# Attention and feed-forward layer on eight cores: where the first bias is added to the residual

## What was changed

The pieces go from 32 to 12: one in each of heads 0 to 11, with one buffer for the piece and one for its slice of the bias, both fetched by SyncE behind the reciprocals of the head before, and added at step 14. These 12 pieces are the rows of tiles 0 to 2. Tiles 3 to 7 are read from the input itself in the output projection, and GpSimd issues for each a transfer that accumulates the first bias, broadcast over the rows, onto the buffer. VectorE waits for that transfer instead of the load. The load of the second bias for tiles 6 and 7 moves behind the last accumulation of the normalised tiles.

```diff
-ROUND_OF_PIECE = {7 + i: i for i in range(14)}
-HEAD_PIECES = {(0, tc): 14 + i for i, tc in enumerate((4, 5, 7, 8, 10, 11, 13, 14, 15))}
-HEAD_PIECES.update({(1 + i // 3, (4, 8, 14)[i % 3]): 23 + i for i in range(9)})
...
             def load_piece(i):
-                if i >= 2:
-                    e.wait_ge(s_xbo[i % 2], 16 * (i // 2))
-                e.dma_start(out=xpiece[i % 2], in_=xn[half(i // 4, 128), half(i % 4, 512)],
-                            ).then_inc(s_xp[i % 2], 16)
+                e.dma_start(out=xpiece[0], in_=xn[half(i // 4, 128), half(i % 4, 512)],
+                            ).then_inc(s_xp, 16)
+                e.dma_start(out=xpiece[1], in_=bor[:, half(i % 4, 512)].to_broadcast([128, 512]),
+                            ).then_inc(s_bq, 16)
...
-            e.dma_start(out=bo_bc[:], in_=bor.to_broadcast([128, 2048]),
-                        ).then_inc(s_bo, 16)
...
-                if r + 1 in ROUND_OF_PIECE:
-                    load_piece(ROUND_OF_PIECE[r + 1])
-                if r in ROUND_OF_PIECE:
-                    store_piece(ROUND_OF_PIECE[r])
...
-                for i in pieces_of(h):
-                    if i < 31:
-                        load_piece(i + 1)
-                    store_piece(i)
+                if 0 < h < 13:
+                    store_piece(h - 1)
+                if h < 12:
+                    if h > 0:
+                        e.wait_ge(s_xbo, 16 * h)
+                    load_piece(h)
...
-            e.dma_start(out=b2v, in_=b2r.to_broadcast([128, 2048])).then_inc(s_b2, 16)
             for s in range(8):
                 if s + 3 < 8:
                     e.wait_ge(d_x1bf, s + 1)
                     e.wait_ge(s_x1w[s % 3], 16 * (s // 3 + 1))
                     e.dma_start(out=xb[s % 3],
-                                in_=xbo_scr[(s + 3) * 128:(s + 4) * 128, :],
+                                in_=xn[(s + 3) * 128:(s + 4) * 128, :],
                                 ).then_inc(s_xb[s % 3], 16)
+            e.wait_ge(s_x1w[2], 32)
+            e.dma_start(out=bias_rows, in_=b2r.to_broadcast([128, 2048])).then_inc(s_b2, 16)
...
+            def add_bias(s):
+                e.wait_ge(s_xb[s % 3], 16 * (s // 3 + 1))
+                e.dma_start(out=xb[s % 3], in_=bor.to_broadcast([128, 2048]), accum_op=ALU.add,
+                            max_dma_last_dim=8192).then_inc(s_xa[s % 3], 16)
             e.wait_ge(s_b2w, 96)
             for s in range(6):
                 e.wait_ge(a_x1, s + 1)
                 e.dma_start(out=x1_scr[half(s, 128), :], in_=xb[s % 3], accum_op=ALU.add,
                             max_dma_last_dim=8192).then_inc(s_x1w[s % 3], 16)
+                if s > 0:
+                    add_bias(s + 2)
...
             def add_bo(i):
-                v.wait_ge(s_xp[i % 2], 16 * (i // 2 + 1))
-                v.tensor_add(xpiece[i % 2], xpiece[i % 2],
-                             bo_bc[:, half(i % 4, 512)]).then_inc(d_xbo, 1)
+                v.wait_ge(s_xp, 16 * (i + 1))
+                v.wait_ge(s_bq, 16 * (i + 1))
+                v.tensor_add(xpiece[0], xpiece[0], xpiece[1]).then_inc(d_xbo, 1)
...
-                if r in ROUND_OF_PIECE:
-                    if r == 7:
-                        v.wait_ge(s_bo, 16)
-                    add_bo(ROUND_OF_PIECE[r])
...
-                    if (h, tc) in HEAD_PIECES:
-                        add_bo(HEAD_PIECES[h, tc])
+                    if h < 12 and tc == 14:
+                        add_bo(h)
...
-                v.wait_ge(s_xb[s % 3], 16 * (s // 3 + 1))
+                if s < 3:
+                    v.wait_ge(s_xb[s], 16)
+                else:
+                    v.wait_ge(s_xa[s % 3], 16 if s < 6 else 32)
```

More of the change, by code:

```diff
@@ L115, in phys @@
     return (n + 1) % 3
-ROUND_OF_PIECE = {7 + i: i for i in range(14)}
 OTHER_X = dict(zip((2, 3, 4, 5, 7, 8, 9, 10), (12, 13, 14, 15, 8, 9, 10, 11)))
-HEAD_PIECES = {(0, tc): 14 + i for i, tc in enumerate((4, 5, 7, 8, 10, 11, 13, 14, 15))}
-HEAD_PIECES.update({(1 + i // 3, (4, 8, 14)[i % 3]): 23 + i for i in range(9)})
-def pieces_of(h):
-    return [HEAD_PIECES[h, tc] for tc in range(16) if (h, tc) in HEAD_PIECES]
 def jobs(h):
@@ L286, in build @@
         x1bf = [H[:, 40960 + i * 2048:40960 + (i + 1) * 2048] for i in range(2)]
-        b2v = H[:, 28672:32768].bitcast(F32)
+        bias_rows = H[:, 28672:32768].bitcast(F32)
         Hf = H[:].bitcast(F32)
@@ L445, in build @@
         s_bias, s_late = sem("s_bias"), sem("s_late")
-        s_bo = sem("s_bo")
         s_b2 = sem("s_b2")
@@ L454, in build @@
         s_x = s_wo = s_x_wo
-        s_xp = [sem("s_xp0"), sem("s_xp1")]
-        s_xbo = [sem("s_xbo0"), sem("s_xbo1")]
+        s_xp, s_bq, s_xbo = sem("s_xp"), sem("s_bq"), sem("s_xbo")
         s_wu = [sem(f"s_wu{i}") for i in range(3)]
@@ L511, in build @@
         g_b2 = sem("g_b2")
+        s_xa = [sem(f"s_xa{i}") for i in range(3)]
         def x_t(c, i):
@@ L552, in store_piece @@
                 e.dma_start(out=xbo_scr[half(i // 4, 128), half(i % 4, 512)],
-                            in_=xpiece[i % 2]).then_inc(s_xbo[i % 2], 16)
+                            in_=xpiece[0]).then_inc(s_xbo, 16)
             e.wait_ge(pe_part, 24)
             e.dma_start(out=b1_sb[:], in_=b1b[:]).then_inc(s_late, 16)
-            e.dma_start(out=bo_bc[:], in_=bor.to_broadcast([128, 2048]),
-                        ).then_inc(s_bo, 16)
             for r in range(NQ):
@@ L572, in _ @@
             store_heads(NQ - 1)
-            load_piece(14)
             for h in range(14):
@@ L594, in _ @@
                                 in_=b2r.to_broadcast([128, 2048])).then_inc(s_b2w, 16)
-                for i in pieces_of(h):
-                    if i < 31:
-                        load_piece(i + 1)
-                    store_piece(i)
-            e.wait_ge(s_xbo[0], 256)
-            e.wait_ge(s_xbo[1], 256)
+                if 0 < h < 13:
[4 more added lines that the diff above has]
+                    load_piece(h)
+            e.wait_ge(s_xbo, 192)
             e.wait_ge(pe_v, 48)
@@ L711, in _ @@
                 load(wslab[2 + g], wvc[8 + g], s_wv[g])
-            e.wait_ge(d_xbo, 32)
-            e.wait_ge(s_xbo[0], 256)
-            e.wait_ge(s_xbo[1], 256)
             for g in range(4):
@@ L763, in add_b2 @@
                 e.wait_ge(a_x1, s + 1)
-                e.tensor_tensor(xb[s % 3], xb[s % 3], b2v, ALU.add).then_inc(g_b2, 1)
+                e.tensor_tensor(xb[s % 3], xb[s % 3], bias_rows, ALU.add).then_inc(g_b2, 1)
+            def add_bias(s):
+                e.wait_ge(s_xb[s % 3], 16 * (s // 3 + 1))
+                e.dma_start(out=xb[s % 3], in_=bor.to_broadcast([128, 2048]), accum_op=ALU.add,
+                            max_dma_last_dim=8192).then_inc(s_xa[s % 3], 16)
             e.wait_ge(s_b2w, 96)
@@ L1424, in _ @@
                             if (hd, c) == (15, 0):
-                                a.wait_ge(s_xbo[0], 256)
-                                a.wait_ge(s_xbo[1], 256)
+                                a.wait_ge(s_xbo, 192)
                             k_out(hd, c)
```

## The program it belongs to

```python
q = (x @ Wq.T + bq) * cos(rot); k = (x @ Wk.T + bk) * sin(rot); v = x @ Wv.T + bv   # per head
attn = softmax(q k^T / sqrt(128) * spiral_weight)
x1 = layernorm(x + (attn @ v) @ Wo.T + bo)
h = gelu(x1 @ proj1.T + proj1_bias)              # exact gelu
out = layernorm(x1 + h @ proj2.T + proj2_bias)
```

## Where the time went without the edit

| what | us |
|---|---|
| time, median of 3 runs | 1734.12 |
| time of the profiled execution | 1733.89 |
| its span on the slowest core (core 1) | 1732.4 |
| spans of all cores | 1723.6 to 1732.4 |
| TensorE busy | 1680.4 (97%) |
| VectorE busy | 1144.7 (66%) |
| ScalarE busy | 757.6 (44%) |
| GpSimd busy | 117.7 (7%) |

### One profiled run, no edit

How to read it: one execution, slowest core, us unless ns; L and a number is a source line. 1 busy time by engine, 2 the same in 40 slices (tenths; PEclk the granted TensorE clock), 3 DMA queues, 4 the chain that set the end, 5 groups by cost and what they waited for, 6 DMA issues and landing times.

```text
span 1732.4 us, 27292 instructions; the slowest of 8 cores (1723.6 to 1732.4 us)
## 1 busy us (share of the span) xinstructions
PE 1680.4 (97%) x9554; PEld 892.3 (52%) x9554; DVE 1144.7 (66%) x1295; ACT 757.6 (44%) x846; POOL 117.7 (7%) x167
## 2 busy tenths in 40 slices
PE   7999999998899999998999999999999999999997
PEld 3444444443334444443444485766758485766743
DVE  0744574457688888668876785756667575756757
ACT  2054454556678888677234322223231322223124
POOL 2000000100000000011001100000000000000000
PEclk9999999999999999999999999999999999999999
DMA  8988978964444341238485544445454545444454
GB/s 133 173 154 163 180 168 175 188 153 128 107 123 121 98 123 62 62 73 195 100 208 144 133 82 90 88 84 93 80 96 75 97 77 94 82 90 88 85 97 194
DMA packets 62474, 205.97 MB, mean 119 GB/s; under 512 B 9172, under 2 KB 9224, under 8 KB 57864
## 3 DMA queue, kind: packets, MB, share of 16 engines
q0 software_dynamic: 32912, 126.92, 42.8%
q1 hardware_dynamic: 29432, 77.32, 13.5%
HBM read 290.65 MB, written 40.48 MB: 191 GB/s over the span
## 4 chain that ended last, share of the span: by engine, by line
PE 83%; DMA 7%; DVE 3%; ACT 2%; issue 2%; DVEq 2%; POOL 0%; ACTq 0%; SPq 0%; POOLq 0%
PE ps L1161 22%; PE ps L1167 20%; PE ps L861 13%; PE ps L795 7%; PE ps L1140 5%; PE ps L991 5%; PE ps L1056 5%; PE ps L1256 3%; DMA H<-wvc 2%; DMA xpieces<-xn 2%; PE ps L786 2%; DVE X L1781 1%; DMA xbo_scr<-xpieces 1%; DMA W<-wvc 1%; ACT X L1407 1%
## 5 line engine op out<-in xcount | busy, mean ns | idle before, releaser
L1407 ACT ACTIVATE X<-ps,neg_b 128x1024 bf16<-128x1024 f32 x256 | 284.7, 1114 | 106.7 <-PE ps L1056 96.5
L1781 DVE TENSOR_TENSOR X<-X 128x1024 f32<-128x1024 f32 x224 | 274.5, 1225 | 81.0 <-ACT X L1407 67.6
L1482 ACT ACTIVATE ps<-ps 128x512 f32<-128x512 f32 x88 | 51.2, 582 | 300.5 <-PE ps L1167 186.7
L991 PE MATMUL ps<-X,H 128*128 128x512 bf16 x512 | 153.0, 380 | 13.3 <-ACT X L1407 7.9
L1056 PE MATMUL ps<-X 128*128 128x512 bf16 x480 | 143.7, 381 | 0.0
L795 PE MATMUL ps<-W,H 128*128 128x512 bf16 x448 | 135.1, 380 | 4.7 <-ACT X L1375 2.6
L861 PE MATMUL ps<-H,W 128*128 128x512 bf16 x560 | 126.9, 379 | 0.0
L1866 DVE TENSOR_TENSOR ps<-ps,H 128x512 f32<-128x512 f32 x88 | 61.5, 699 | 82.7 <-PE ps L1161 67.0
L1872 DVE TENSOR_TENSOR ps<-ps,H 128x1024 f32<-128x1024 f32 x32 | 39.4, 1232 | 97.6 <-PE ps L1161 97.6
L1476 ACT ACTIVATE H<-ps 128x512 f32<-128x512 f32 x88 | 52.4, 595 | 101.9 <-PE ps L1167 80.4
L1884 DVE TENSOR_TENSOR H<-ps,H 128x1024 f32<-128x1024 f32 x56 | 68.6, 1225 | 37.7 <-PE ps L1167 37.5
(11 more groups left out here) (264 smaller groups left out, 2995.2 us busy)
## 6 DMA issues: line engine op xcount, KB each, us to landing
H<-wu POOLq DMA_DIRECT2D x22, 1024.0 KB, 8.2
W<-wpair POOLq DMA_DIRECT2D x21, 1024.0 KB, 11.8
W<-wu POOLq DMA_DIRECT2D x20, 1024.0 KB, 8.1
b_bc<-wu POOLq DMA_DIRECT2D x20, 1024.0 KB, 8.1
H<-xtc POOLq DMA_DIRECT2D x16, 512.0 KB, 15.3
xpieces<-xn SPq DMA_DIRECT2D x32, 256.0 KB, 5.6
xbo_scr<-xpieces SPq DMA_DIRECT2D x32, 256.0 KB, 3.9
H<-xbo_scr SPq DMA_DIRECT2D x8, 1024.0 KB, 8.3
```

The lines of the kernel that those rows point to most:

```text
L991: ins = t.matmul(bank[4 + sc], v_blk(h // 4, tc)[:, half(h % 4, 128)], pbuf[n % 3][:, half(sc, 512)], start=(tc == 0), stop=(tc == 15))
L1407: a.activation(out=pbuf[n % 3], in_=pair[turn(h, tc) % 2], func=AF.Exp, bias=neg_b[:, h:h + 1]).then_inc(a_exp, 1)
L1781: v.tensor_add(acc, acc, pbuf[n % 3]).then_inc(d_acc, 1)
```

## Timing with the edit

The edit cost 3.0% of the run time.

The kernel became slower: 1788.5 us, the median of four executions, against 1736.3 us for the kernel before in the same comparison, ratio 1.0297, 95% interval 1.0244 to 1.0351. The profiled execution took 1792.3 us; its slowest core, core 6, has a span of 1790.4 us, its quickest 1752.8 us. The cores of the kernel before lie within 9 us of each other, these within 38 us.

The account below looks back on a forecast made before the run. TensorE was taken to bound the kernel almost everywhere, so only its idle time or work late for it counts. The sum was 1734 - 10 + 2.5 + 5, about 1731 us, range 1721 to 1746 us.

Parts of the forecast that it names:

- one piece per head, fetched some ten steps before it is used: Early heads: fetching this way should remove VectorE's in-order wait for residual pieces, which holds back TensorE's sums; about 10 us faster.
- The gain: Early heads, 390 to 500 us: about 10.3 of TensorE's 12.0 us idle are extra and should go; about 10 us faster.
- 10 less 2.5: Heads: about 10 us gained in the early heads, less 2 to 3 us lost in heads 4 to 11.
- fourteen pieces: Projection rounds: the pieces taken out lie under a TensorE already full, so nothing was counted for them.
- The addition of a piece at step 14: Heads 4 to 11: about 0.7 us on VectorE against 0.47 us slack; some 0.3 us lost per head, 2 to 3 in all.
- The projection: Output projection: tiles 6 and 7 should come late, so the first round behind it starts about 5 us late.
- The bias transfer: Output projection: accumulating the bias onto a loaded tile, behind another accumulation in GpSimd's order, estimated at 8 us.
- the load of a tile: Output projection: loading a tile before the bias is accumulated onto it, taken as 6.4 us.
- the time after which a buffer comes round: Output projection: a tile buffer is used again after three tiles of 14.8 us, 44 us.
- The nearly 38 us: Output projection: two accumulations, a load and about 12 us of VectorE and ScalarE work, filling a buffer's 44 us turn.
- The way to the other side: Output projection: accumulations take 12 us or more, every tile from 4 on is late, TensorE loses 20 us; about 1746 us.

## Looking back

### Why the prediction was wrong

The prediction was 1731 us, in a range of 1721 to 1746; the kernel took 1788.5 us. The main cause is the transfer order in heads 4 to 9, which cost about 44 us on the slowest core and 31 us in the mean of the cores; the transfers of the first bias in the projection cost another 16 and 12 us.

**The step that failed: "one piece per head, fetched some ten steps before it is used", hence no wait.** A piece is a part of the residual, to which VectorE adds the first bias at step 14 of the 16 steps of a head. It is not fetched early: in head 4 its load is issued 1.3 us before VectorE reaches that step. SyncE's list of a head first works off the reciprocals (up to step 5), then in heads 4 to 9 a 1 MB broadcast of the second bias, then stores the last piece from the only buffer, waits for that store, and only then loads the next piece and its slice of the bias. In the kernel before the broadcast stood at that place too, but no piece stood behind it. Counted from the issue of the store, a head leaves 11.0 us until VectorE reaches step 14 (490.80 to 501.78 in head 4). The chain took 9.3 us for the store and 7.4 us for the slice of the bias, medians of six heads: 16.7 us. From the issue of the store to the landing of the slice it was 13.7 to 21.1 us in the single heads. In heads 1 to 3, 10 and 11 of the same execution, without the broadcast, it was 7.9 to 8.8 us, and VectorE did not wait for a piece. VectorE works in order, so its wait of up to 9.8 us passed to the split sum at the end of the head and to TensorE, which waited 42.8 us for that sum in place of 3.5 us.

With the load and the store put ahead of the broadcast the chain took 10.3 us and the heads went from 528.7 to 498.1 us in the mean; with the store alone moved to the start of the head the load took 10.1 us, still behind the broadcast, and the heads took 495.1 us. Either is just within 11 us, both are without room, and single cores still waited 4 to 8 us. With both done, no core waited for a piece. The broadcast itself holds up only the store. The load goes out after it has landed, and is long where it falls behind two weight transfers of GpSimd (9.4 to 11.6 us, against 4.6 to 5.3 without them); that second part is read from the trace and was not tested by a run.

The Trainium skill, "DMA: Bandwidth & Descriptors", section "Queues, rings and completion order", says that SyncE has one ring on each of the 16 transfer engines and that each engine takes the descriptors of a ring in order, while completion is not first in, first out. This case agrees as far as it goes: a 256 KB store issued directly behind the 1 MB broadcast landed 0.5 to 1.3 us behind it in each of six heads and took 8.4 to 9.8 us, against 4.1 to 4.8 us in the heads without a broadcast.

**The gain was rightly placed, and its size was nearly right.** The forecast was about 10 us in the early heads. From the start of the heads to the split sum of head 3 the kernel as changed took 138.1 us in the mean in place of 147.0. It loses more than that a few heads later. With the store at the start of the head, the load ahead of the broadcast and the bias transfers left out, the kernel took 1727.8 us, 0.43% under the one before (0.26 to 0.60%), some 7 us. That this equals the forecast 10 less 2.5 is partly luck. In the mean of the cores the early heads gave 8.4 us, heads 4 to 11 took 3.4 us back, and 1.8 us came from the stage ahead of the heads, out of which fourteen pieces had been taken and for which nothing was counted.

**The addition of a piece at step 14**, in front of the split sum, was forecast to cost 0.3 us in each of heads 4 to 11, 2 to 3 us in all. In the kernel with both repairs and without the bias transfers there are nine waits for the split sum, 2.8 or 2.9 us together on every core, and these heads take 3.4 us longer. This step held.

**The projection** was forecast to lose 5 us and lost 12 us in the mean, 16 us on the slowest core. That the bias transfers cause the loss is right: with them left out it is zero on every core. Three terms were off. The bias transfer was put at 8 us, between a plain broadcast of 4.7 and an accumulation of 10.9, and took 13.6; the load of a tile was put at 6.4 us as before and took 9.0. And the time after which a buffer comes round was put at 44 us, three times the 14.8 us between VectorE's additions to tiles 5 and 6 (892.60 and 907.38 us). The tiles ahead of these follow each other faster in the kernel before; the first additions to tiles 2 and 3 there are:

```profile
863.89 0.68 DVE L1831 TENSOR_TENSOR H<-ps,H 128x512 f32<-128x512 f32 x1
...
875.16 0.69 DVE L1831 TENSOR_TENSOR H<-ps,H 128x512 f32<-128x512 f32 x1
```

The buffer of tile 2 comes round for tile 5 after 28.7 us, that of tile 3 for tile 6 after 32.2 us. The nearly 38 us that were added up for a turn did not fit even with the lengths assumed, and the waits came at each of tiles 3 to 7, not at 6 and 7 alone.

In the kernel with pieces ahead of the broadcast the projection lost 14.7 us in the mean. Of this, 8.3 us remained when the same transfers went onto a buffer that nobody read, and about 3 us when GpSimd issued those without waiting for the load of a tile. So roughly 6 us are the tile's own wait, 5 us GpSimd's order and 3 us slower transfers. These shares are differences of means, and the last two are not cleanly parted.

The same page of the Trainium skill, section "Issuing engines are not separate DMA queues", says that transfers issued by different engines run on the same 16 transfer engines and interleave. The trace agrees: with five accumulations added that nobody waited for, SyncE's loads of a tile went from 7.9 to 12.3 us.

**The way to the other side** that the prediction named, accumulations of 12 us or more and 20 us lost in the projection, came close for that stage (11.4 us for the tiles and 13.6 us for the bias, and 16 us lost on the slowest core). What it lacked was any loss in the heads behind the ones that were to gain.

What stays open is why some cores had longer transfers in the heads than others in the same execution (490 to 501 us with the same program, pieces ahead of the broadcast and no bias transfers). With both repairs done the cores lie at 490.6 to 495.4 us.

### What to carry to other kernels

When a transfer with a deadline is moved, read the whole issue list of the engine that it moves to. What stands in front of it in the same queue counts: here a store that takes 4.1 to 4.8 us without a 1 MB broadcast in front took 8.4 to 9.8 us behind one, as long as the broadcast itself. A store, a wait and a load in a single buffer add up to one chain that must fit between the events at its two ends. Put the transfer with the deadline ahead of the large one without, and leave room, since the slowest of eight cores sets the time: with 10.3 us of chain in 11.0 us, four cores still waited 4 to 6 us.

An accumulation put between a load and its reader should be counted at its measured length under the traffic that it joins, with the order of its issuing engine, not at the length of a lone transfer. Read the time that a buffer takes to come round from the buffer's own two uses, not from the distance of one pair of tiles.

### What the hardware showed that was not expected

An accumulation of 1 MB that took 9.9 us beside ordinary traffic took 16.0 us when a second one of the same size was issued between each two of them.

When TensorE stood still in the heads its granted clock fell too. Between 510 and 689 us it was at the lower of its two levels, 1.2 GHz, for 40.8 us in five stretches, the first of which began while TensorE stood still for the split sum of head 4. Its mean from 500 to 700 us was 0.90, against 1.00 before and 1.00 with the pieces in time, both of them the level of 2.4 GHz. That adds to the waiting: on the slowest core heads 4 to 11 grew by 54.5 us (from 202.7 to 257.2), TensorE's idle time there by 44.1 us and its busy time by 10.4 us.
